# A macaron block with routed experts: another order of expert blocks, and later passes for four chunks

**Trace summary.** The page is one execution under the profiler, slowest core; times in us unless marked ns, Lnnn a source line. Parts: engine busy times, 40 slices in busy tenths (PEclk is TensorE's granted clock), DMA queues, the critical chain, the costliest instruction groups (busy, mean ns, idle before and its releaser), DMA issues.

```text
span 933.8 us, 28785 instructions
## 1 busy us (share of the span) xinstructions
PE 815.9 (87%) x9547; PEld 722.7 (77%) x9578; DVE 659.1 (71%) x1902; ACT 547.8 (59%) x1256; POOL 568.0 (61%) x543
## 2 busy tenths in 40 slices
PE   2477899999549999999989999997999999999992
PEld 2355689998449898989767778897898899899771
DVE  6885976778156888787588789887866646566674
ACT  3544476785426767667644656665766666666540
POOL 3577707665772377642448774775070777777775
PEclk9967999999869999999999999998999999999996
DMA  7935435576424464634443343553443676689632
GB/s 223 285 103 126 137 75 136 141 163 153 121 60 121 100 146 109 136 93 106 117 92 89 80 123 94 117 123 88 92 113 107 152 152 150 158 188 184 151 106 82
DMA packets 232794, 118.87 MB, mean 127 GB/s; under 512 B 141586, under 2 KB 223313, under 8 KB 232657
## 3 DMA queue, kind: packets, MB, share of 16 engines
q1 hardware_dynamic: 216270, 83.44, 37.2%
q0 software_dynamic: 16384, 33.59, 14.6%
HBM read 25.99 MB, written 59.51 MB: 92 GB/s over the span
## 4 chain that ended last, share of the span: by engine, by line
PE 56%; DVE 18%; issue 8%; POOL 8%; ACT 7%; DMA 2%; SPq 1%; ACTq 0%; POOLq 0%; DVEq 0%
PE yps L678 8%; PE yps L679 7%; PE yps L680 7%; PE hps L655 7%; PE hps L656 7%; PE hps L654 7%; POOL yg L539 4%; PE c L622 3%; POOL slots_in L525 3%; PE c L589 3%; ACT xn L760 3%; DVE gl L1109 3%; ACT g L796 3%; DVE st L890 3%; PE c L582 2%
## 5 line engine op out<-in xcount | busy, mean ns | idle before, releaser
L525 POOL DMA_INDIRECT slots_in<-xhl,idx x256 | 281.7, 1100 | 229.9 <-DVE idx L970 130.9
L796 ACT ACTIVATE g<-hps,b1t 128x256 f32<-128x256 f32 (+1 forms) x832 | 350.0, 519 | 111.8 <-PE hps L656 109.6
L1109 DVE TENSOR_TENSOR gl<-g 128x1024 bf16<-128x1024 f32 x240 | 289.7, 1223 | 156.5 <-ACT g L796 154.5
L678 PE MATMUL yps<-w2h,g 128*128 (+1 forms) x1920 | 337.7, 222 | 27.1 <-DVE gl L1109 27.1
L539 POOL DMA_INDIRECT yg<-slots_out,gix x256 | 277.6, 1084 | 126.7 <-issue 76.8
L679 PE MATMUL yps<-w2l,g 128*128 (+1 forms) x1920 | 337.1, 222 | 0.0
L680 PE MATMUL yps<-w2h,gl 128*128 (+1 forms) x1920 | 337.0, 222 | 0.0
L655 PE MATMUL hps<-xT,w1h 128*128 128x256 bf16 (+1 forms) x832 | 245.6, 295 | 2.3 <-issue 0.7
L656 PE MATMUL hps<-xT,w1l 128*128 128x256 bf16 (+1 forms) x832 | 245.2, 295 | 0.0
L654 PE MATMUL hps<-xT,w1h 128*128 128x256 bf16 (+1 forms) x801 | 233.6, 292 | 4.4 <-issue 2.4
L678 PEld LDWEIGHTS yps<-w2h,g 128*128 128x128 bf16 x1920 | 191.1, 100 | 33.7 <-issue 24.5
(11 more groups left out here) (140 smaller groups left out, 666.9 us busy)
## 6 DMA issues: line engine op xcount, KB each, us to landing
slots_out<-yout SPq DMA_DIRECT2D x88, 256.0 KB
slots_in<-xhl SPq DMA_DIRECT2D x16, 512.0 KB, 3.4
slots_in<-zero SPq DMA_DIRECT2D x54, 128.0 KB
X<-in_L_attn_x_dram SPq DMA_DIRECT2D x8, 512.0 KB, 4.5
wst<-in_L_ffn_w_dram SPq DMA_DIRECT2D x16, 256.0 KB, 4.5
slots_in<-xhl,idx POOLq DMA_INDIRECT x256
yg<-slots_out,gix POOLq DMA_INDIRECT x256
out_dram<-X SPq DMA_DIRECT2D x32, 128.0 KB
```

What stands on the lines that cost most here:

```text
L525: pool.indirect_dma_start(xbuf[:, :], bass.IndirectOffsetOnAxis(idx[:, f % 2, a:a + 1], 0), xhl[:, f % 2, a % TILES, :], None).then_inc(sc ...
L678: pe.matmul(bank[:, t, :], gh, at_expert(w2h, e, cols), start=False, stop=False)
L796: last = act.activation(g32[:, n % 2, j, own], hps[j][:, own], ACT.Gelu, bias=b1t[:, bass.ds(e * HC + j, 1)])
L1109: dve.tensor_tensor(gl[:, g, j:j + 2, :], g32[:, g, j:j + 2, :], top_halves(g32[:, g, j:j + 2, :]), ALU.subtract)\
```

**Starting point.**

| | before |
|---|---|
| median of 3 runs | 934.0 us (931.93 to 934.83) |
| the profiled execution's own time | 935.53 us |
| its span | 933.8 us |
| TensorE matmul busy | 815.9 us (87%) |
| VectorE / ScalarE / GpSimd busy | 659.1 / 547.8 / 568.0 us |
| TensorE busy from 250 to 275 us | 8.07 of 25 us |
| TensorE busy from 900 to 925 us | 15.04 of 25 us |
| start of the last bias matmul (L669), with which the last block's second half begins | 912.1 us |

**Reference program.**

```python
x = x + 0.5 * ffn(layernorm(x))         # routed and shared experts
x = x + attention(layernorm(x))         # 16 heads of 8
x = x + 0.5 * ffn(layernorm(x))         # the same weights again

def ffn(xf):                            # 32 x 256 tokens of 128
    logits = xf @ gate_w + gate_b
    top_w, top_i = top_k(logits, 2)     # 2 of 8 experts
    gw = softmax(top_w)
    out = sum over e of combine[:, e] * (gelu(xf @ w1[e] + b1[e]) @ w2[e] + b2[e])
    return out + gelu(xf @ ws1 + bs1) @ ws2 + bs2   # hidden 512
```

**Patch.** ORDER lets group 3 run right after the shared blocks of L 1, splits the shared blocks of L 2 into four ahead of group 4 and four behind group 5. START moves the passes of chunks 0 to 3 (L 2) later by 6, 5, 4 and 3 half-steps, those of L 4 and 5 earlier. In SENDS the first gather of group 3 goes ahead of one scatter. The stores of the output have a table of their own, STORE_AT, as the last shared blocks decide when a chunk is done.

```diff
-ORDER = (("S", 0, 0, 8), ("R", 0), ("R", 1), ("R", 2), ("S", 1, 0, 8), ("S", 2, 0, 8), ("R", 3), ("R", 4),
-         ("R", 5), ("S", 3, 0, 8))
+ORDER = (("S", 0, 0, 8), ("R", 0), ("R", 1), ("R", 2), ("S", 1, 0, 8), ("R", 3), ("S", 2, 0, 4), ("R", 4),
+         ("R", 5), ("S", 2, 4, 8), ("S", 3, 0, 8))
-START = ((-12, -8, -4, 0), (10, 18, 26, 34), (48, 60, 72, 84), (112, 124, 136, 148), (187, 195, 203, 211), (219, 227, 237, 244))
+START = ((-12, -8, -4, 0), (10, 18, 26, 34), (54, 65, 76, 87), (112, 124, 136, 148), (172, 186, 194, 202), (210, 218, 228, 236))
-LAST = dict(combine0=0, combine1=1, store=10)
+LAST = dict(combine0=0, combine1=1)
+STORE_AT = ((182, 196, 224, 226), (230, 234, 240, 246))
 SENDS = (
...
-         ("g", 3, 2), ("f", 3, 0), ("g", 3, 3), ("f", 3, 1), ("f", 3, 2), ("f", 3, 3), ("g", 4, 0), ("g", 4, 1), ("g", 4, 2),
+         ("g", 3, 2), ("f", 3, 0), ("g", 3, 3), ("f", 3, 1), ("f", 3, 2), ("g", 4, 0), ("f", 3, 3), ("g", 4, 1), ("g", 4, 2),
...
-    LAST_STEP = max(TOTAL, (max(START[5]) + LAST["store"]) // 2 + 1)
+    LAST_STEP = max(TOTAL, max(STORE_AT[1]) // 2 + 1)
...
-                    if "store" in at:
-                        store_chunk(L, s)
+                for L in (4, 5):
+                    for s in range(PER_GROUP):
+                        if STORE_AT[L - 4][s] == h:
+                            store_chunk(L, s)
```

**Predicted.** TensorE was taken as the bound, its holes being waits of the in-order engines. The terms -18 - 13 + 16 + 2 = -13 us gave 920 us, 8 times in 10 between 908 and 931 us.

**Outcome.** The kernel now needs 1.4% more time.

The changed kernel takes 946.91 us (median of 4 runs, 945.43 to 948.62); the kernel before took 933.76 us beside it. The ratio is 1.0143, with a 95% interval from 1.012 to 1.0167: it is 13 us slower, where 13 us faster was forecast.

A forecast was written before the change was run, and what follows sets the result against it.

The forecast's parts named there:

- the charge of 2 us: Passes of chunks 0 to 3 following each other at 11 half-steps instead of 12: 2 us lost.
- The gap near 250 us: TensorE stands 22.8 us behind VectorE's wait for chunk 0's gather; moving that combine from half-step 48 to 54 gains 18 us.
- The opening of group 3: At block 60, input waits for chunk 3's scatter until near 529 us, TensorE arrives at about 513 us: 16 us lost.
- The end: After the last block: with 12 blocks instead of 8 behind the last routed block, gathers finish while TensorE works: 13 us gained.
- The new order of blocks: Reordered shared blocks and earlier group 3: 16 us lost where group 3 opens, 13 us gained at the end.
- The slower case: Wait at group 3's opening doubles to over 30 us, denser passes also hold splits back: about 938 us; slower given 0.11.

**Why the prediction was wrong.**

The main cause of the slowdown is the spacing of the passes of chunks 0 to 3, 11 half-steps instead of 12 (a pass is a chunk's combining, attention and routing, run between the blocks, and two half-steps make a block). It alone costs 28 us: with the starts at 54, 66, 78 and 90 in place of 54, 65, 76 and 87 the changed kernel took 918.46 us (ratio 0.9811 to the kernel before) instead of 946.91 (ratio 1.0143), and by the traces it is 28.2 us ahead of the changed kernel when block 59 has had its gl split, the step of VectorE by which blocks are counted here.

- **The term that failed** was the charge of 2 us for passes that follow each other more closely. The prediction gives no reason for its size. The trace shows 31 us lost between the splits of blocks 32 and 50, 17.5 of them in idle time of TensorE and some 10 in its clock, while every engine is less busy than before. What the closer spacing changed was the order of work on ScalarE. A pass takes 20 half-steps, so two passes overlap, and at 11 the next chunk's first normalisation falls into the half-step of the older chunk's second one. It then runs ahead of the older chunk's split and copies, and the gate product on TensorE waits for those copies, 3.5 to 3.9 us in each of three overlaps.
- **The wait was dear because of the clock.** At each of these waits TensorE's granted clock falls to half, the level of 1.2 GHz, for 10.2 us (from 328, 383 and 437 us of the trace); the gate took 3.58 us instead of 1.85. The Trainium skill (TensorE: Matmul & The Clock Gate, What's actually happening) says of this clock that "the default state is throttled, and activity releases the throttle". The trace agrees in that the clock fell in a stretch of 4 us with 0.13 us of work (mean 0.83 there, 0.51 in the 9 us behind it). That it stayed at half through those 9 us, with 8.95 us of work, the sentence does not explain.
- **That the order and not the density is the larger part** is shown by moving that one normalisation by one half-step, at the same spacing of 11: 925.58 us, 21 us back. The 7 us that still part this kernel from the one at a spacing of 12 (918.46 us) are there in the traces at block 59, 8.3 us: TensorE is idle 3.1 us more from block 24 on and works 9.3 us more at half clock. Waits of 4.7 us for the bank that holds the ranks are among it; the rest was not taken apart.
- **The gap near 250 us** was right in kind and smaller than charged. 18 us were forecast for starting the first pass later. The changed kernel is 18 us further ahead at block 32 than at block 24, but that match is in part luck. TensorE's wait fell by 11.5 us, from 22.8 to 11.3, and its work at half clock from 9.7 to 5.0 us; the other 4 us are products of the passes that are only put off. At block 59 the kernel with the late first start and the spacing of 12 is 15.7 us ahead of the kernel before, and over the whole run (918.46 us) it is 15.3 us faster than the changed kernel with the starts of chunks 0 to 3 put back to 48, 60, 72 and 84 (933.76 us).
- **The opening of group 3** was right: 16 us were charged for a block that waits for a scatter behind a gather, and 15 us were lost: TensorE waited 12.6 us and then worked 5.9 us at half clock. With the starts put back to those of the kernel before, whose times the forecast had used, it waited 15.5 us and lost 18 us.
- **The end** was right in size and wrong in its reason. 13 us were forecast, because the last gathers would no longer have to wait for the last routed block; the time behind the last split fell from 22.5 to 10.8 us, so 11.7. But the last gathers of the kernel before did not wait for the last routed block. Its store was issued at 874.54 us, and the first gather of those rows began at 883.70 us, straight behind another gather (timeline of SyncE and GpSimd in the kernel before):

```profile
874.54 0.38 SPq L398 DMA_DIRECT2D slots_out<-yout  x1
...
883.70 0.99 POOL L539 DMA_INDIRECT yg<-slots_out,gix  x1 [0.30 <-issue]
```

  What sets the end of the gathers is how long GpSimd pauses before them. In the kernel before it stands 21.84 us for the slots of the last scatter and 4.31 us for the store of group 3, and then issues eight gathers without a pause, up to 926.3 us, 15.0 us behind the last split (timeline of GpSimd):

```profile
722.04 0.95 POOL L525 DMA_INDIRECT slots_in<-xhl,idx  x1 [21.84 <-DVE idx L970]
...
748.75 0.97 POOL L539 DMA_INDIRECT yg<-slots_out,gix  x1 [4.31 <-DMA slots_out<-yout]
```

  In the changed kernel group 3 is done eight blocks earlier, and SENDS puts its first gather ahead of that scatter:

```profile
726.01 0.97 POOL L544 DMA_INDIRECT yg<-slots_out,gix  x1 [0.30 <-issue]
```

  Both pauses are gone. The gathers end at 933.7 us, 7.4 us later than before, but only 0.8 us behind the last split. So by the traces it is the early end of group 3 together with the swap in SENDS that moves the end, not the blocks behind group 5; no run tested the two apart.
- **The new order of blocks** was taken for a small loss, 16 us against the 13 us at the end, and the test bore this out: with the new order of blocks, sends and stores and the old starts the kernel took 933.76 us, ratio 0.9998. What it gains at the end, and some 5 us between blocks 61 and 119 that no term foresaw, it gives back where group 3 opens.
- **The slower case** that the prediction named put the danger at the opening of group 3, a wait of over 30 us there. It named the denser passes in passing, but not as a cost of their own.

By the traces the sum is, from block 24 on: 15 us gained by the later first start and 28 us lost by the spacing (to block 59), 15 us lost at the opening, 5 us gained up to block 119, 12 us gained at the end. That is 11 us slower; as the changed kernel was 0.9 us ahead at block 24, its span is 9.9 us longer. Only the term of 2 us is wrong by more than the 6 us by which like stretches of two traces differ.

**What to carry to other kernels.**

When software-pipelined stages overlap on engines that work in order, a change of their spacing must be read as a change of each engine's order: list, for the new offset, which parts of two stages fall into the same step and which goes first. Look above all at a short copy that another engine waits for, standing behind a long operation of the next stage that nobody needs yet. A low busy share says nothing against such a loss: here every engine was emptier in the slower kernel. On TensorE it pays to look at the granted clock behind a wait: here waits of 3.5 to 3.9 us were each followed by half clock, 10.2 us in all, so that they cost a second time.

Two kernels compared at a block while one of them has put work off show a gain that is not there yet. Compare them where both have done the same work.

**What the runs showed of the hardware.**

TensorE's records show its clock at two levels only, full and half. In the changed kernel a wait of 3.9 us went with half clock for 10.2 us, although TensorE was busy 8.95 of the 9 us from 384 us on, mostly with float32 products of the gate and the attention. In the kernel before, waits of 1.9 to 2.0 us at similar places (366, 414 and 462 us) were each followed by half clock for 3.4 us, and one of 1.8 us at 319 us by none. In the changed kernel with the starts of chunks 0 to 3 put back, whose schedule is the same up to there, waits of 1.8 to 2.3 us at those four places were followed by none: its clock is full from 279 to 511 us. So in two executions of the same schedule waits of 2 us went with half clock in one and not in the other; that is 10 us at half clock between blocks 32 and 59, worth 5 of the 6 us by which these two traces differ at block 59. The waits of 3.5 to 3.9 us went with half clock for 10.2 us all five times that they occur, three in the changed kernel and two in the kernel before with the later starts alone.
